# New opening of an adaLN transformer block: normalised x on ScalarE and VectorE, high part of h straight from PSUM, three Q projections interleaved by k

### What is the reference?

```python
mod = (silu(c) @ wmod).reshape(8, 6, 1, -1)            # c: (8, 512), wmod: (512, 3072)
sa, ca, ga, sb, cb, gb = (mod[:, i] for i in range(6))
ga, gb = sign(ga) * max(|ga|, 0.25), sign(gb) * max(|gb|, 0.25)
h = layernorm(x) * (1 + ca) + sa                       # x: (8, 512, 512) f32
x = x + ga * attention(h)                              # Wq, Wk, Wv, Wo: 512 x 512; 8 heads of 64
h = layernorm(x) * (1 + cb) + sb
x = x + gb * ffn(h)                                    # quantised, hidden size 1408, silu(gate) * up
```

### What was edited?

- xn: VectorE makes row tile 0 and ScalarE tiles 1 to 3, right after rstd; GpSimd made all four. The Newton step of rstd now runs ahead of the modulation products on VectorE.
- scale (CA): VectorE sums k = 0 to 2 only; TensorE takes the last k with c_silu as its operand, and the load of CA comes in three parts.
- h: ScalarE writes the high part directly from PSUM, VectorE makes h32 (all but the last tile) and all of the low part. The first half of Wq's high part is made on VectorE, the second on GpSimd by k.
- Projections: Q of pairs 0, 1 and 2 are interleaved by k in three banks (high by high, then low part of h, then low part of Wq), then K of pairs 0 and 1, then values of tile 0, scores of head 0, values of the other tiles, scores of head 1.
- The products of the later modulation kinds (GA, SB, CB, GB) and their loads are put at later places in the queues of ScalarE, VectorE, GpSimd and SyncE.
- The counts of dummy transposes are 72, 3 after each turned tile but the last, 6 and 8; they were 60, 6, 17 and 0, 4, 9, 0 ahead of the features.

```diff
@@ -56,7 +56,11 @@
 FIRST_OF_SECOND = 2 * EARLY
 LO_RING, RAW_RING = 4, 2
 
-WARM_START, WARM_TURNS, WARM_NORM, WARM_FEATURES = 60, 6, 17, (0, 4, 9, 0)
+WARM_START, WARM_TURNS, WARM_SCALES, WARM_NORM = 72, 3, 6, 8
+
+
+MADE = [(0, 0), (1, 0), (2, 0), (0, 1), (1, 1), (2, 1), (3, 0), (3, 1)]
+TAKEN = [(0, 0), (1, 0), (0, 1), (2, 0), (1, 1), (2, 1), (3, 0), (3, 1)]
 
 
 def place_in_ring(i):
...
@@ -364,13 +371,19 @@
             c0 = place_in_ring(i) * HALF
             return buffer[:, c0:c0 + t1 - t0]
 
-        def use_of(pair, qk):
-
-            return 2 * pair + qk
+        def made(pair, qk):
+
+            return MADE.index((pair, qk)) + 1
+
+        def taken(pair, qk):
+
+            return TAKEN.index((pair, qk)) + 1
+
+        PJ_BANKS = {(1, 0): PVB, (2, 0): SC[1], (0, 1): SC[0]}
 
         def pj_bank(pair, qk):
 
-            return PVB if pair < 2 and qk else PJ
+            return PJ_BANKS.get((pair, qk), PJ)
 
         def pv_bank(h):
 
...
@@ -426,23 +438,22 @@
             sp.dma_start(small[:, :], cols).then_inc(small_loaded, 16)
             for t in range(ST):
                 sp.dma_start(xr[:, t, :], x[t * P:(t + 1) * P, :]).then_inc(x_loaded[t], 16)
-            load_mod_halves(SA)
-            load_mod_halves(CA)
+            load_mod_parts(SA, ((0, 2), (2, 4)), sa_loaded)
+            load_mod_parts(CA, ((0, 2), (2, 3), (3, 4)), ca_loaded)
             load_w(0)
             load_w(1)
             load_w(2)
             sp.dma_start(bv_h[:, :], b_v).then_inc(bv_loaded, 16)
+            spread_q(1)
             load_wmod(GA)
             load_wmod(SB)
+            spread_k(1)
 
             sp.wait_ge(norm_turned, KT)
             load_wmod(CB)
 
-            sp.wait_ge(h_lo_first, KT // 2)
-            sp.wait_ge(h_lo_last, KT // 2)
+            sp.wait_ge(h_lo_done, KT)
             load_wmod(GB)
-            spread_q(1)
-            spread_k(1)
             spread_q(2)
 
             sp.wait_ge(v_ready, ST)
...
@@ -491,7 +502,7 @@
             def step_of_projection(i, pair, qk):
 
                 part, k = divmod(i, KT)
-                return ((0, 2, 1)[part] if pair == 0 and qk == 1 else part), k
+                return ((0, 2, 1)[part] if pair < 2 and qk == 1 else part), k
 
             def project(bank, pair, qk, steps=range(3 * KT)):
 
...
@@ -619,57 +631,87 @@
                 for _ in range(count):
                     pe.transpose(PVB[:, 0:P], ident[:, :], ident[:, :])
 
-            def first_projection(pair, qk):
-                n = use_of(pair, qk)
-                if n >= 2:
-
-                    pe.wait_ge(pj_done, n - 1)
+            def first_queries():
+
+                for k in range(KT):
+                    pe.wait_ge(h_hi_done, k + 1)
+                    if k == 0:
+                        pe.wait_ge(w_hi_done[0], 1)
+                    if k >= KT // 2:
+                        pe.wait_ge(wq_hi_last, k - KT // 2 + 1)
+                    for pair in range(3):
+                        pe.matmul(pj_bank(pair, 0), W_hi[0][:, k, pair * P:(pair + 1) * P], hT_hi[:, k, :],
+                                  start=(k == 0), stop=False)
+                for k in range(KT):
+                    pe.wait_ge(h_lo_done, k + 1)
+                    for pair in range(3):
+                        pe.matmul(pj_bank(pair, 0), W_hi[0][:, k, pair * P:(pair + 1) * P], hT_lo[:, k, :],
+                                  start=False, stop=False)
+                for half in range(2):
+                    pe.wait_ge(w_lo_done[0], half + 1)
+                    for pair in range(3):
+                        for k in range(half * KT // 2, (half + 1) * KT // 2):
+                            mm = pe.matmul(pj_bank(pair, 0), W_lo[0][:, k, pair * P:(pair + 1) * P], hT_hi[:, k, :],
+                                           start=False, stop=(k == KT - 1))
+                        if half:
+                            mm.then_inc(pj_ready, 1)
+
+            def first_keys(pair):
+
+                if pair == 1:
+
+                    pe.wait_ge(pj_done, taken(0, 0))
                 for i in range(3 * KT):
-                    part, k = step_of_projection(i, pair, qk)
-                    if n == 0 and part == 0:
-                        keep_warm(WARM_FEATURES[k])
-                        pe.wait_ge(h_hi_done, k + 1)
-                    if n == 0 and part == 2:
-                        if k < KT // 2:
-                            pe.wait_ge(h_lo_first, k + 1)
-                        else:
-                            pe.wait_ge(h_lo_last, k - KT // 2 + 1)
+                    part, k = step_of_projection(i, pair, 1)
                     if pair == 0 and part == 0 and k % 2 == 0:
-                        pe.wait_ge(w_hi_done[qk], k // 2 + 1)
+                        pe.wait_ge(w_hi_done[1], k // 2 + 1)
                     if pair == 0 and part == 1 and k % 2 == 0:
-                        pe.wait_ge(w_lo_done[qk], k // 2 + 1)
-                    mm = project(pj_bank(pair, qk), pair, qk, (i,))
+                        pe.wait_ge(w_lo_done[1], k // 2 + 1)
+                    mm = project(pj_bank(pair, 1), pair, 1, (i,))
                 mm.then_inc(pj_ready, 1)
 
             def turn_norm(t):
-                pe.wait_ge(ln_done, t + 1)
+                if t == 0:
+                    pe.wait_ge(ln_first, 1)
+                else:
+                    pe.wait_ge(ln_done, t)
                 for f in range(KT):
                     mm = pe.transpose(NORM_BANKS[f][:, t * P:(t + 1) * P], xn[:, t, f * P:(f + 1) * P], ident[:, :])
                     if t == ST - 1:
                         mm.then_inc(norm_turned, 1)
 
+            def scale_columns():
+
+                pe.wait_ge(ca_loaded[2], 16)
+                pe.wait_ge(silu_step, 3)
+                for f in range(KT):
+                    pe.matmul(PJ[:, f:f + 1], wmod_st[CA][:, KT - 1, f * P:(f + 1) * P],
+                              c_silu[:, KT - 1:KT], start=(f == 0), stop=False)
+                pe.wait_ge(mod_prod[CA], 1)
+                for f in range(KT):
+                    mm = pe.matmul(PJ[:, f:f + 1], wmod_st[CA][:, KT - 2, f * P:(f + 1) * P],
+                                   ones[:, 0:1], start=False, stop=(f == KT - 1))
+                mm.then_inc(mod_mm, 1)
+
 
             pe.wait_ge(const_ready, 1)
             keep_warm(WARM_START)
-            turn_norm(0)
+            for t in range(ST):
+                turn_norm(t)
+                if t < ST - 1:
+                    keep_warm(WARM_TURNS)
             mod_columns([SA], SC[0], 0)
-            turn_norm(1)
-            turn_norm(2)
-            turn_norm(3)
-            keep_warm(WARM_TURNS)
-            mod_columns([CA], SC[1], 0)
+            keep_warm(WARM_SCALES)
+            scale_columns()
             keep_warm(WARM_NORM)
 
-            first_projection(0, 0)
-            first_projection(0, 1)
+            first_queries()
+            first_keys(0)
+            first_keys(1)
             values(0)
-            first_projection(1, 0)
             scores(0, range(ST))
-            values(1)
-            first_projection(1, 1)
-            first_projection(2, 0)
-            values(2)
-            values(3)
+            for t in range(1, ST):
+                values(t)
             scores(1, range(ST))
 
             def fill(h, steps):
...
@@ -957,31 +999,36 @@
 
 
             act.wait_ge(const_ready, 1)
+            act.wait_ge(rstd_done, 1)
+            for t in range(1, ST):
+                act.activation(xn[:, t, :], xr[:, t, :], ACT.Identity, bias=shift[:, t:t + 1],
+                               scale=rstd[:, t:t + 1]).then_inc(ln_done, 1)
             act.wait_ge(mod_mm, 2)
-            act.activation(modc[:, CA, :], SC[CA][:, 0:KT], ACT.Identity, bias=ones[:, 0:1], scale=1.0)\
+            act.activation(modc[:, CA, :], PJ[:, 0:KT], ACT.Identity, bias=ones[:, 0:1], scale=1.0)\
                 .then_inc(mod_col, 1)
             act.wait_ge(mod_col, 2)
             for f in range(KT):
                 act.wait_ge(norm_turned, f + 1)
-                act.activation(h32[:, f, :], NORM_BANKS[f], ACT.Identity, bias=modc[:, SA, f:f + 1],
-                               scale=modc[:, CA, f:f + 1]).then_inc(h32_done, 1)
+                act.activation(hT_hi[:, f, :], NORM_BANKS[f], ACT.Identity, bias=modc[:, SA, f:f + 1],
+                               scale=modc[:, CA, f:f + 1]).then_inc(h_hi_done, 1)
+            act.activation(h32[:, KT - 1, :], NORM_BANKS[KT - 1], ACT.Identity, bias=modc[:, SA, KT - 1:KT],
+                           scale=modc[:, CA, KT - 1:KT]).then_inc(h32_last, 1)
             split_hi(1, 0)
             split_hi(1, 1)
+            split_hi(2, 0)
             act.wait_ge(bq_ready, 1)
-            split_hi(2, 0)
+            proj_hi(0, 0)
             split_hi(2, 1)
-            proj_hi(0, 0)
-            mod_scaled(GA)
+            proj_hi(1, 0)
             proj_hi(0, 1)
             k_copy()
+            proj_hi(2, 0)
```

(135 more changed lines are left out.)

### What does the profiler show before the change?

How to read it: one execution, slowest core, us unless ns; L and a number is a source line. 1 busy time by engine, 2 the same in 40 slices (tenths; PEclk the granted TensorE clock), 3 DMA queues, 4 the chain that set the end, 5 groups by cost and what they waited for, 6 DMA issues and landing times.

```text
span 204.5 us, 2784 instructions; the slowest of 8 cores (199.6 to 204.5 us)
## 1 busy us (share of the span) xinstructions
PE 184.8 (90%) x994; PEld 153.9 (75%) x994; DVE 142.2 (70%) x251; ACT 119.7 (59%) x222; POOL 84.1 (41%) x83
## 2 busy tenths in 40 slices
PE   6949879999999999898899986999999999999950
PEld 6939768888888788576576764789998788889930
DVE  1687598687789969499797797888635454435491
ACT  3000758875276868999999638666576655423300
POOL 5259520659034797677697980221100000000050
PEclk9985969999999999999999999999999999999997
DMA  4999999331376469569995000000000000000014
GB/s 93 287 319 338 330 309 287 99 77 30 75 184 255 109 196 306 163 170 303 281 349 234 0 3 0 3 0 0 3 0 2 0 3 0 0 0 0 3 54 160
DMA packets 10898, 25.68 MB, mean 126 GB/s; under 512 B 1280, under 2 KB 1280, under 8 KB 10880
## 3 DMA queue, kind: packets, MB, share of 16 engines
q1 hardware_dynamic: 10880, 25.45, 40.7%
HBM read 20.47 MB, written 1.05 MB: 105 GB/s over the span
## 4 chain that ended last, share of the span: by engine, by line
PE 54%; DVE 19%; ACT 14%; issue 4%; DMA 4%; POOL 1%; SPq 1%; DVEq 0%; ACTq 0%
PE banks L803 11%; PE banks L502 11%; PE banks L578 5%; PE banks L552 5%; DMA wmod_stage<-wmod 4%; PE banks L822 3%; PE banks L828 3%; ACT square_out L948 3%; PE banks L538 3%; PE banks L539 2%; ACT pr L910 2%; ACT w_ff L955 2%; DVE gate_diag L1267 2%; PE banks L561 2%; PE banks L512 2%
## 5 line engine op out<-in xcount | busy, mean ns | idle before, releaser
L1528 POOL TENSOR_TENSOR pr<-pr,rinv 128x512 f32<-128x512 f32 x30 | 32.1, 1093 | 19.6 <-DVE rinv L1197 19.4
L803 PE MATMUL banks<-h_lo,w_ff 128*128 128x256 f32 (+1 forms) x136 | 26.2, 315 | 0.4 <-DVE h_lo L1403 0.4
L803 PE MATMUL banks<-h_hi,w_ff 128*128 128x256 f32 (+1 forms) x136 | 26.2, 315 | 0.1
L910 ACT ACTIVATE pr<-banks,negmax 128x512 f32<-128x512 f32 x32 | 22.0, 696 | 3.3 <-DVE negmax L1192 3.2
L1638 POOL TENSOR_TENSOR xr<-xr,t 128x512 f32<-128x512 f32 x2 | 2.6, 1334 | 51.8 <-DVE t L1440 51.8
L1201 DVE TENSOR_TENSOR pt_lo<-banks,pt_hi 128x512 fp32r<-128x512 f32 x32 | 20.9, 683 | 4.3 <-ACT pt_hi L916 4.3
L803 PEld LDWEIGHTS banks<-h_hi,w_ff 128*128 128x128 f32 x136 | 21.0, 190 | 2.8 <-issue 0.5
L803 PEld LDWEIGHTS banks<-h_lo,w_ff 128*128 128x128 f32 x136 | 20.7, 190 | 2.2 <-DVE h_lo L1403 0.6
L916 ACT ACTIVATE pt_hi<-banks 128x512 fp32r<-128x512 f32 x32 | 18.8, 607 | 5.1 <-PE banks L552 5.1
L1449 DVE SCALAR_TENSOR_TENSOR a_sb<-tanh_sb,banks 128x256 f32<-128x256 f32 (+1 forms) x17 | 8.5, 499 | 18.3 <-ACT tanh_sb L1070 17.8
L552 PEld LDWEIGHTS banks<-ident,pr 128*128 128x128 f32 x128 | 14.3, 140 | 6.9 <-DVE pt_lo L1201 5.1
(11 more groups left out here) (151 smaller groups left out, 408.8 us busy)
## 6 DMA issues: line engine op xcount, KB each, us to landing
w_raw<-w_ffn SPq DMA_DIRECT2D x11, 768.0 KB, 10.3
wmod_stage<-wmod SPq DMA_DIRECT2D x4, 1024.0 KB, 15.0
wmod_stage<-wmod SPq DMA_DIRECT2D x4, 512.0 KB, 9.0
kt<-k_hi SPq DMA_DIRECT2D x12, 128.0 KB, 2.3
xr<-x SPq DMA_DIRECT2D x4, 256.0 KB, 4.5
wq_stage<-w_q SPq DMA_DIRECT2D x2, 512.0 KB, 12.5
wk_stage<-w_k SPq DMA_DIRECT2D x2, 512.0 KB, 14.1
wv_stage<-w_v SPq DMA_DIRECT2D x2, 512.0 KB, 14.0
```

What stands on the lines that cost most here:

```text
L803: mm = pe.matmul(bank, lhs, (h2_lo if part == 1 else h2_hi)[:, k, t0:t1], start=(n == 0), stop=(n == KT * parts - 1))
L910: act.activation(pr[:, h % 2, st, :], SC[st], ACT.Exp, bias=negmax[:, h % 2, st:st + 1], scale=1.0, accum_out=ssum[:, h % 2, st:st + 1]).t ...
L1528: pool.tensor_tensor(row_, row_, rinv[:, h % 2, st:st + 1].to_broadcast([P, S]), ALU.mult)\
```

### How fast was the old version?

| what | before |
|---|---|
| time, median of 3 runs (lowest to highest) | 206.17 us (205.76 to 206.19) |
| time of the profiled execution | 206.39 us |
| its span on the slowest core (core 1); spans of all cores | 204.5 us; 199.6 to 204.5 us |
| busy on core 1: TensorE, VectorE, ScalarE, GpSimd | 184.8, 142.2, 119.7, 84.1 us |
| granted TensorE clock, 0 to 10, 10 to 20, 20 to 30, 30 to 40 us, then on | 1.00, 0.69, 0.84, 0.96, then 1.00 |
| DMA share in the same four stretches | 0.67, 1.03, 0.99, 0.71 |
| VectorE busy of 10 us, in 20 to 30, 30 to 40, 40 to 50, 50 to 60 us | 7.52, 7.45, 8.01, 8.09 |

### What was expected?

Opening bound by waits of TensorE to about 27 us, then by TensorE; nearly 9 us earlier at the heads, less 2 to 3 us of waits, gives about 6 us off 206.17: 200.0 us, range 197.2 to 203.2.

### What happened to the run time?

Change in run time: +7.3%.

| | before | after |
|---|---|---|
| median of 4 runs (lowest to highest) | 206.18 us (205.76 to 207.34) | 221.27 us (220.51 to 221.40) |
| ratio, 95% interval | | 1.0729 (1.0693 to 1.0765) |
| span of the slowest core in the profile | 204.5 us (core 1) | 219.5 us (core 4) |
| span and mean granted clock of core 7 | 199.6 us, 0.976 | 208.2 us, 0.957 |

The change makes the kernel 7.3% slower. One remark is needed to read the numbers: in all four executions after, one or more pairs of cores ran most of the time at a granted clock of 0.81, and the time is that of such a core.

The account below looks back on a forecast made before the run.

Parts of the forecast that it names:

- That the opening is bound by TensorE's waits and gets shorter: Opening to about 27 us: bound by waits of TensorE; with the change, TensorE reaches the heads nearly 9 us earlier.
- VectorE's part: Opening: VectorE's high-part, h32, low-part and split work ends near 25.5 us, so the 36 Q matmuls end near 27.3 us.
- That TensorE would then run on without a pause to the heads by 48 us: After the Q matmuls: the remaining 88 take 20 us, TensorE at the heads by about 48 us instead of 56.73.
- its opposite case, The strongest way to the other side: Heads 0 to 2: postponed products and later loads take back all 9 us, ending at 207 us; slower had chance 0.04.
- That only 2 to 3 us would be given back to the postponed products: First two heads: TensorE waits 2 to 3 us, with GB's product on VectorE and SB's on ScalarE and GpSimd.
- That the granted clock would fall less, as the waits get short: TensorE's granted clock: should fall less since the waits get short; no size given.

### Why was the prediction wrong?

It forecast 200.0 us, some 6 us less than 206.2; the kernel takes 221.27 us. The outcome has two causes. The main one is that the lead of the opening is lost, with interest, to the products of the later modulation kinds and their loads: 8.5 us between the slowest core before (204.5 us) and the slowest core after that was never at a granted clock of 0.81 (213.0 us), and 3.8% on another chip where no core was held at it. The other is that clock of 0.81 on pairs of cores, which adds 6.5 us to the slowest span (213.0 to 219.5 us) and about as much between executions on the other chip (215.0 us without it, 221.7 and 222.2 us with it).

**That the opening is bound by TensorE's waits and gets shorter: held, but the lead was too large in the sum.** The prediction put the end of the 36 Q matmuls at 27.3 us; it came at 29.07 us on a core at 1.00 from 23 us on, and at 29.35 us on one at 0.81. VectorE's part, which was to set this, ended at 25.99 us on the first, near the 25.5 us of the prediction, but all 12 matmuls with the low part of Wq, 2.9 us, came behind it, where the prediction left 1.8 us. The first scores, which stand behind 24 more projection matmuls than before, begin on core 7 at 38.00 us, against 37.26 us before. The 24 are 5.4 us of TensorE, so the lead there was 4.7 us, where the prediction had 9 at the loop over the heads. It had read the 9 us off core 1, the slowest, which came to the heads at 56.73 us; core 7 was there at 54.49 us, and 48 us would have been only 6.5 us earlier.

**That TensorE would then run on without a pause to the heads by 48 us: this step failed.** The prediction's sum had no term for the loads, which stand only in its opposite case; it took them to be early enough and didn't follow SyncE's queue. There CB's load had been put behind copies that wait for the projections of pair 1: issued at 42.59 us, landed at 52.73 us, while the DMA engines had been idle from 25 to 33 us. VectorE waited 8.3 us for it with the low parts of two value tiles behind it in its queue, and TensorE 6.8 us for these. It entered the heads at 56.85 us, 2.4 us later than the same core before instead of earlier. With CB's and GB's loads issued first and nothing else changed, a core at full clock entered at 52.24 us; the two executions without a pair at 0.81 took 208.2 and 210.3 us, 1.4% over the kernel before (0.5 to 2.4%), where the changed kernel without 0.81 is 3.8% over it. These two figures come from different chips.

**That only 2 to 3 us would be given back to the postponed products: mis-sized.** At full clock, with the loads first, heads 0 and 1 took 8.1 and 9.0 us instead of 6.0 and 7.3, or 3.8 us more, and another 2.65 us were waited for the value tiles, because CB's sums, 2.33 us with GpSimd idle, took 5.89 us while GpSimd added GA's product. That is 6.5 us, against a lead of 4.7: the core ended at 201.3 us, 1.7 us behind the 199.6 us of core 7 before, as the two figures give (6.5 less 4.7). With three quarters of the four products left out as well, the wait for the value tiles was gone, the heads took 6.5 and 7.7 us on a core that was at 1.00 for most of them, and the time was 203.92 us beside 209.54 us for the kernel before on that chip (0.9732, 0.9701 to 0.9763). The interleaved projections were still in that kernel, so they aren't what takes the gain; the products are, though which of the four, and how much of the 0.9732 is merely less work, is not shown. The Trainium skill, "SBUF — State Buffer", section "Who interferes with whom", says that a VectorE instruction with two SBUF inputs contends with a GpSimd instruction that reads SBUF. The trace agrees: 1.96 us for each of the three sums beside GpSimd, 0.78 us without. Two further rows have the size of the 3.8 us in the heads, though no run changed them one by one: GB's product ahead of the first low part of the turned weights (1.9 us later than before), and four small operations of VectorE that took 2.99 us instead of 0.86 while GpSimd added SB's product.

**That the granted clock would fall less, as the waits get short: wrong in sign.** The fall to 1.2 GHz before the projections did get rarer (on all eight cores of the traced execution before the change, on three after it), but in the changed kernel pairs of cores went to 0.81 at about 24 us and stayed until beyond 175 us, with 3.15 us for 12 matmuls instead of 2.72. Nothing in the profile before showed this level, so it stood neither in the sum nor in the range. The Trainium skill, "TensorE: Matmul & The Clock Gate", section "Seeing it yourself", describes a limit of 13/16 of the clock for a whole die once three of its cores run dense matmuls. The level agrees (0.81). The extent does not always: in the changed kernel it came by pairs of cores (2 and 3, 4 and 5, with 0, 1, 6 and 7 of the same dies never at 0.81), and there the measurement decides; in the kernel before it took cores 4 to 7 together once, and with more dummy transposes each die as a whole on another chip.

**Whose doing 0.81 is, stays partly open.** It isn't proper to the change: the kernel before went into it once, at 223.18 us, and with more dummy transposes on another chip all its cores did, for 15 to 26 us only, at a time of 208.12 us. On the chips where it lasts long the changed kernel went into it in 6 of 9 executions and the kernel before in 1 of 20 (by the mean clocks of the cores, and for four of the 20 by the time alone). On one chip four variants and the kernel before were run side by side. With TensorE idle for some 3 us ahead of xn, as in the kernel before (7 executions) and in the changed kernel with that stretch put back (10), a pair went to 0.81 in 1 of 17 executions, the one of 221.02 us. Without the stretch, as in the changed kernel with its loads first (5) and in the kernel before with the stretch filled by dummy transposes (5), it did in 6 of 10; the kernel before so filled took 218 to 219 us in three of them. On another chip the filled kernel before had none in four, the unchanged one 1 in 9, and the changed one 2 in 5. So a denser opening raises its odds, clearly on one chip; a rule that names the pair in advance isn't found, and the obvious one, both cores of the pair at 1.00 up to the dense stretch, fails on a pair that met it and stayed at full clock.

**The strongest way to the other side, as stated, was right in kind:** the postponed products and their loads taking back the whole lead. It stood at 207 us with a chance of 0.04. Without 0.81 that course took 214 to 215.4 us. The range had no room for it since the load's place in the queue wasn't costed, and none for 0.81.

### What carries over to other kernels?

Before counting a lead, follow the postponed work through the queue of every engine, SyncE's too: a load that stands behind a copy which waits for a result is issued with that result, whatever the DMA engines do meanwhile, and one operation of VectorE that waits for it holds all that stands behind it. Work that was free beside a bound TensorE is no longer free once TensorE comes earlier; take it from the busy share of the other engines in the stretch that is to become shorter. On eight cores, look at the granted clock of each core before explaining a difference between two kernels, and compare cores at the same clock.

### What did the runs show of the hardware that was not expected?

- A granted clock of 0.81, on some chips held by pairs of cores (0 and 1, 2 and 3, 4 and 5, 6 and 7) from about 24 us to 183 to 185 us, once by the four cores of a die; on another chip by all cores of each die, for 15 us on one and 26 us on the other.
- VectorE's sum of two SBUF tiles of 128 x 512 took 1.96 us beside GpSimd (5.89 us for three), 0.78 us alone (2.33 us for three). Four operations on 128 x 128 with one SBUF tile as input took 2.99 us beside GpSimd, 0.86 us alone.
- TensorE fell to 0.50 in the pause of 6.8 us ahead of the heads and stayed there into the work that followed: eight transposes took 1.97 us instead of 1.04.
